# A context's three key tiles added on GpSimd, and the ones product for their mean cut from three tiles to one

## The diff under test

GpSimd adds columns 0 to 127 of the three tiles of `key_rows` into `key_sum`, a free part of the tile `turned`, ahead of the rotary work of the same context. `sum_keys` waits for these adds and not for ScalarE's copy, and multiplies one tile, not three, with the ones.

```diff
+            key_sum = turned[0:KROWS, KTILES:KTILES + KVC // ROPE].rearrange("p t s r -> p (t s r)")
...
+            keys_added = sem("keys_added")
...
                 def rotate(b):
                     who, value = drains_until(place["K", (b, 1)])
                     pool.wait_ge(drain_act, value)
+
+                    rows = key_rows[b % 2][:, :, 0:KVC]
+                    count(pool.tensor_tensor(key_sum, rows[:, 0, :], rows[:, 1, :], ALU.add))
+                    pool.tensor_tensor(key_sum, key_sum, rows[:, 2, :], ALU.add).then_inc(keys_added, 1)
                     if b > 0:
                         pool.wait_ge(keys_rot, b)
...
                 def sum_keys(b, r):
                     if b == 0:
                         pe.wait_ge(pads_set, 2)
-                    stored("K", b, 1)
-                    for k in range(KTILES):
-                        mm = pe.matmul(r[0:1, 2 * KW:2 * KW + KVC], ones[:], key_rows[b % 2][:, k, 0:KVC],
-                                       start=(k == 0), stop=(k == KTILES - 1))
-                    return mm
+                    pe.wait_ge(keys_added, b + 1)
+                    return pe.matmul(r[0:1, 2 * KW:2 * KW + KVC], ones[:], key_sum, start=True, stop=True)
```

## What the kernel has to compute

```python
kv_c = kv @ W_kvc                       # 8 contexts, 375 rows, 128 columns
k_rope = _rope(kv_c @ W_kr, lk)
scores = jnp.where(good[:, None, :, :], scores, NEG)   # a query sees the keys seg-8 .. seg
attn = jax.nn.softmax(scores, axis=-1)
```

## The kernel as it stood

| | before |
|---|---|
| time, median of 3 runs | 671.78 us (671.46 to 673.21) |
| the profiled execution | 672.39 us, span 670.6 us |
| mean granted TensorE clock | 0.962 |
| PE busy | 606.2 us (90%), 4443 instructions |
| DVE busy | 498.9 us (74%), 798 instructions |
| ACT busy | 330.3 us (49%), 801 instructions |
| POOL busy | 214.7 us (32%), 193 instructions |

### One profiled run, no edit

How to read it: one execution, slowest core, us unless ns; L and a number is a source line. 1 busy time by engine, 2 the same in 40 slices (tenths; PEclk the granted TensorE clock), 3 DMA queues, 4 the chain that set the end, 5 groups by cost and what they waited for, 6 DMA issues and landing times.

```text
span 670.6 us, 11485 instructions
## 1 busy us (share of the span) xinstructions
PE 606.2 (90%) x4443; PEld 446.8 (67%) x4443; DVE 498.9 (74%) x798; ACT 330.3 (49%) x801; POOL 214.7 (32%) x193
## 2 busy tenths in 40 slices
PE   5999999999999996768998999999999999978753
PEld 5699967876787663248897596684875858635321
DVE  1897899899989886652753756969879789777574
ACT  1677665566566665502424054362742635533433
POOL 3143442442153013036072614545146352020110
PEclk9999999999999997879997999999999999998986
DMA  8986482362345623044010101010010100000000
GB/s 300 419 236 160 130 187 48 103 152 58 96 85 116 222 86 113 10 131 80 1 48 12 37 7 42 1 42 7 17 49 0 42 23 2 17 0 17 0 16 31
DMA packets 40271, 52.72 MB, mean 79 GB/s; under 512 B 25995, under 2 KB 30738, under 8 KB 38682
## 3 DMA queue, kind: packets, MB, share of 16 engines
q1 hardware_dynamic: 32729, 34.71, 17.4%
q0 software_dynamic: 7488, 17.29, 10.3%
HBM read 43.46 MB, written 4.16 MB: 71 GB/s over the span
## 4 chain that ended last, share of the span: by engine, by line
PE 43%; DVE 8%; POOL 2%; ACT 2%; issue 1%; DVEq 0%; POOLq 0%
PE ring L1250 12%; PE ring L1182 5%; PE ring L1267 4%; PE s_ps L1218 3%; PE ring L1188 3%; PE ring L1169 3%; PE ring L1241 3%; PE ring L1287 2%; PE s_ps L1213 2%; PE ring L1204 1%; PE ring L1199 1%; POOL rows_kv L257 1%; PE ring L1230 1%; DVE w_in L85 1%; DVE hq L90 1%
## 5 line engine op out<-in xcount | busy, mean ns | idle before, releaser
L645 PE MATMUL proj_ps<-x_t,w_in 128*128 128x224 f32 x512 | 107.9, 365 | 6.7 <-DMA w_in<-in_w_qk 6.6
L257 POOL DMA_INDIRECT rows_kv<-key_table,row_idx x64 | 64.2, 1004 | 148.6 <-PE ring L1241 94.6
L645 PEld LDWEIGHTS proj_ps<-x_t,w_in 128*128 128x128 f32 x512 | 96.3, 194 | 10.5 <-issue 6.6
L1250 PE MATMUL ring<-w_in,oc_t 128*128 128x512 f32 x224 | 97.3, 592 | 0.0
L842 ACT ACTIVATE prob<-score_ps,smax 112x112 f32<-112x112 f32 x256 | 66.1, 368 | 53.0 <-DVE smax L921 53.0
L1250 PEld LDWEIGHTS ring<-w_in,oc_t 128*128 128x128 f32 x224 | 42.3, 190 | 50.6 <-issue 50.2
L1121 POOL TENSOR_TENSOR w_in<-w_in,up 128x1024 f32<-128x1024 f32 (+1 forms) x12 | 24.7, 2082 | 90.4 <-ACT w_in L1421 90.4
L921 DVE TENSOR_REDUCE smax<-score_ps 112x8 f32<-112x896 f32 x32 | 34.8, 1088 | 17.6 <-PE score_ps L666 17.1
L1523 DVE SCALAR_TENSOR_TENSOR xprob<-outside,s_ps 112x1024 f32<-112x1024 bf16 x8 | 9.8, 1222 | 46.3 <-PE s_ps L1218 46.3
L1349 ACT ACTIVATE q_n<-ring 128x448 f32<-128x448 f32 x32 | 17.0, 574 | 46.4 <-PE ring L1188 46.4
L1425 ACT ACTIVATE up<-w_in,hs 128x1408 f32<-128x1408 f32 x6 | 8.8, 1469 | 57.8 <-DVE hs L1560 57.8
(11 more groups left out here) (176 smaller groups left out, 1310.2 us busy)
## 6 DMA issues: line engine op xcount, KB each, us to landing
rows_kv<-in_ctx_t SPq DMA_DIRECT2D x8, 750.0 KB, 5.0
w_in<-in_w_o SPq DMA_DIRECT2D x4, 1024.0 KB, 5.1
w_in<-in_w_qk SPq DMA_DIRECT2D x3, 1024.0 KB, 14.5
raw<-in_w_down POOLq DMA_DIRECT2D x4, 704.0 KB, 7.2
key_table<-key_rows POOLq DMA_DIRECT2D x8, 281.2 KB, 7.7
x_t<-in_x_t SPq DMA_DIRECT2D x4, 448.0 KB, 4.7
x_all<-in_x SPq DMA_DIRECT2D x1, 1792.0 KB, 9.5
out<-x_all SPq DMA_DIRECT2D x7, 256.0 KB, 2.0
```

Source lines behind the costliest of these rows:

```text
L257: pool.indirect_dma_start(rows_kv[half][:, t, :], None, table[:], bass.IndirectOffsetOnAxis(row_idx[:, b * NT + t:b * NT + t + 1], 0))\
L645: mm = pe.matmul(r[:, i * 2 * T:(i + 1) * 2 * T], wqk[:, j, 2 * e + i, c, :], x_t[pair % 2][:, c, :], start=(c == 0), stop=(c == DC - 1))
L1250: mm = pe.matmul(r[:, :], oc_t[:, h, at:at + P], wvo[:, h, :], start=(h == 0), stop=(h == NH - 1))
```

## Forecast, written ahead of the run

The prediction took TensorE, nearly always busy, to bound the first stage. Minus 1.8 us from shorter products and plus 0.8 us from two waits made about minus 1.0 us: 670.8 us, range 669.0 to 672.8.

## On the chip

Run time went up by 0.6%.

| | before | after |
|---|---|---|
| time, median | 673.19 us | 676.70 us |
| executions, six each | 671.46 to 674.71 us, and one of 907.52 us | 673.71 to 678.83 us |
| ratio after to before | | 1.006, 95% interval 1.0036 to 1.0085 |
| the profiled execution | 672.39 us, span 670.6 us | 673.71 us, span 671.9 us |
| PE busy | 606.2 us, 4443 instructions | 601.7 us, 4411 instructions |

The change makes the kernel 0.6% slower. The ratio leaves out the slow execution of before at 907.52 us. The profiled execution of after is the quickest of its six, so this trace shows 1.3 us of a loss of 3.5 us by the medians and 4 by the ratio; a second trace further down shows more of it.

The account below looks back on a forecast made before the run.

Parts of the forecast that it names:

- the delayed rotary work and table stores have room before they are read: On GpSimd, behind the new adds: the work pushed later was claimed to be in time; no cost in the sum.
- What bounds the stage: First stage, where the key sums lie: TensorE nearly always busy, 12.00 of 12 us in the first window shown.
- the two shared places: Steps at 127 and 183 us shared by part 1 and the next part 0: about 0.4 us net lost at each.
- The gain of the shorter product: Key sums on TensorE: 0.44 us saved per context, at most 3.5 us for eight; minus 1.8 us expected outside the shared steps.
- six contexts: Contexts outside the two shared steps: about four savings expected to reach the end, minus 1.8 us, at most minus 2.6.
- the spacing of the records: Key sum on TensorE: six records starting about 0.11 us apart, so four fewer give 0.44 us.
- VectorE's lack of slack: First stage: savings of about two of six contexts expected lost where VectorE has hardly any slack.
- TensorE's own wait for the adds: At 127 and 183 us TensorE waits 0.4 to 1.3 us, say 0.9, for GpSimd; about 0.4 us net, twice.
- The strongest way to a slower end: GpSimd adds over 1 us each slow VectorE, which absorbs savings elsewhere: near 674 us; slower by over 0.3% given 0.10.

## Afterwards

### Why the prediction was wrong

The forecast was 670.8 us, no change within 0.3%: 1.0 us below the 671.78 us that the first three runs of before gave. The kernel went from 673.19 to 676.70 us instead, 0.6% slower and beyond the range.

**The main cause** is a store that the prediction never followed. GpSimd works in order: turn this context's keys, store the *previous* context's mean row, store the keys. ScalarE may not write the next mean into `mean_row` until that store has landed. Behind ScalarE's write wait the rest of ScalarE's work and the PSUM bank that TensorE wants. The adds were put in front of all this. At the first of the two places where two parts of the keys share a step, GpSimd's way from its first operation to the store grew from 3.09 to 5.03 us. ScalarE's waits on the store grew from 10.5 us (2 times) to 16.7 us (5 times), and TensorE waits 0.71 us for the bank in both places, where it had waited 0.2 us at most. This is shown by undoing. With the adds alone, nothing reading them, the kernel took 676.93 us, as slow as the changed one (676.70). With the store of the mean row put ahead of the adds, the changed kernel took 670.12 us, 0.44% faster than before and level with the kernel before in the same order (670.09 us).

**The step that failed** is the sentence that the delayed rotary work and table stores have room before they are read, which put their delay at nothing in the sum. That was argued from the table, which is read only when the stage ends. It overlooked a second thing that waits for a store: the writer of its source buffer. The trace of before had it in plain sight, in the waits of ScalarE, "ACT mean_row <- DMA key_table<-mean_row: 10.5, 2, 5.5", and as 4.92 us of idle time in ScalarE's row at 131 us. ScalarE is busy only half of the time (49%), which may be why it looked harmless. But behind its two waits TensorE waited 1.05 and 1.37 us for ScalarE's `att_t`, and putting the store first in the kernel before took these waits away and made it 0.56% faster.

**What bounds the stage** was read rightly as TensorE. From 54 to 246 us it is busy 11 to 12 of 12 us in every window of the changed kernel but three (8.89, 9.92 and 10.82 us), and those lie at the two shared places; there the loss is.

**The gain of the shorter product** was expected at 1.8 us from six contexts and 0.44 us in each of the two shared places, 2.7 us in all. Per product the 0.44 us that the prediction took from the spacing of the records was right (0.82 us became 0.38 us). The sum of them was too large. A product over one tile, which leaves two tiles of three out of the mean, took 672.20 us in place of 672.99, 0.8 us less. With the mean row's store put first as well, it took 668.26 us in place of 670.09, 1.8 us less by the medians and 1.2 by the means. So part of the saving was taken back by the store, and not only by VectorE's lack of slack, as the prediction held: without any adds ScalarE's waits on the store grew from 10.5 to 12.7 us. Why no more than about half of the possible 3.5 us comes through with the store first, VectorE or something else, no run shows.

**TensorE's own wait for the adds**, expected at 0.9 us in two places and a net 0.4 us each, was 1.02 and 1.03 us, and the next scores came 0.65 and 0.67 us later. The mechanism was right; net it was 0.2 us too small in each place. It is not what made the kernel slower, as the adds alone, for which TensorE does not wait, cost as much. Once the store is out of the way the adds still cost about 1.9 us (670.12 against 668.26 us), which is about these two places: 0.65 and 0.67 us lost, and twice 0.44 us of saving given up.

**The strongest way to a slower end** that the prediction named, long adds with the savings absorbed by VectorE, near 674 us, had the sign and not the cause. The first add took 1.14 us at 126 us, and VectorE's operations beside GpSimd's grew by 0.07 to 0.27 us each; but the kernel with the adds alone loses nothing at the step of the adds, and 2.36 and 1.70 us one step after.

**What stays open**: the trace of the changed kernel at 673.71 us and the one at 675.99 us have the same loss in the steps concerned, 2.4 us, of 3.5 us between the medians. The second trace also has a lower granted clock around the change of stages (0.77 against 1.00 from 300 to 312 us). That a later end of the first stage brings the lower clock was not tried. Nor were the adds put behind the store and the rotary work, or run alone with the store first.

### What to carry to other kernels

Work put into an in-order queue delays everything behind it, and a store has two kinds of waiters: who reads what it writes, and who overwrites what it reads. Before adding to a queue, follow both for each instruction behind the new ones, and look for waits on a DMA in the rows of an engine that seems idle enough. A saving upstream of such a wait can be given back at it; here moving one small store ahead of the rotary work was worth more (2.9 to 3.8 us) than the product that was shortened (0.8 us).

### What the runs showed of the hardware

In these traces GpSimd's time for one operation changes with what VectorE runs beside it. The first add of 125x128 took 1.14 us at 126.12 us of the changed kernel and 0.57 us at 138.00, and both times it ended 0.3 us after the end of VectorE's product of two inputs (126.95 and 138.25 us), by the timelines of POOL and DVE:

```profile
126.12 1.14 POOL L580 TENSOR_TENSOR turned<-key_rows 125x128 f32<-125x128 f32 x1 [3.40 <-ACT key_rows L830]
...
138.00 0.57 POOL L580 TENSOR_TENSOR turned<-key_rows 125x128 f32<-125x128 f32 x1 [4.88 <-ACT key_rows L830]
...
125.86 1.09 DVE L934 TENSOR_TENSOR prob<-prob,sinv 112x896 f32<-112x896 f32 x1
...
130.79 0.96 DVE L85 SCALAR_TENSOR_TENSOR summ<-mag,summ 128x512 f32<-128x512 f32 x1
...
137.16 1.09 DVE L934 TENSOR_TENSOR prob<-prob,sinv 112x896 f32<-112x896 f32 x1
```

The Trainium skill ("SBUF — State Buffer", section "SBUF: two separate sides") describes a pair of ports that GpSimd or VectorE locks for a whole instruction, against VectorE's faster modes or its operations with two inputs in SBUF; the other waits for its end. Those two adds agree with it.

The way to the mean row's store varied in a like manner. The last rotary add (125x192) took 0.59 us in the kernel before the change, where it began at 129.00 us, just ahead of VectorE's reduction of the scores at 129.01. In the changed kernel it took 1.71 us, where it began 0.16 us after that reduction:

```profile
129.00 0.59 POOL L582 TENSOR_TENSOR key_rows<-key_rows,turned 125x192 f32<-125x192 f32 x1
```

```profile
129.49 1.71 POOL L588 TENSOR_TENSOR key_rows<-key_rows,turned 125x192 f32<-125x192 f32 x1
```

With the one-tile product alone it began 0.44 us after the reduction and took 1.43 us. Both of these ended 1.87 us after the start of the reduction, which lasts 1.09 us itself: the end stood at the same distance in both, and not the length. Which of VectorE's operations in that stretch held GpSimd back the trace doesn't tell. VectorE's next operation with two inputs took 0.96 us in place of 0.69 in the changed kernel.
